# Soft mixture of experts: logits kept in PSUM, the batch maximum subtracted by a matmul, the experts' product in column groups, the sums of weights moved to GpSimd

## The chip, the cores and the metric

The kernel is one program on one NeuronCore of a Trainium2 chip. It runs four blocks of a transformer-like model one after the other. The metric is the device time of one execution in microseconds (us). The changed kernel touches only the second stage of the program, the soft mixture of experts of block L1.

## The reference: what is computed

The input of the stage is `x`, 16 batches of 256 tokens with 128 features, normalised. There are 64 experts with 32 slots each, 2048 slots in all.

```python
logits = jnp.einsum('bmd,dnp->bmnp', x, phi)
dispatch = jax.nn.softmax(logits, axis=0)                       # over the 16 batches
combine = jax.nn.softmax(logits.reshape(bsz, m, n * p), axis=-1) # over the 2048 slots
slots = jnp.einsum('bmd,bmnp->bnpd', x, dispatch)
y = jnp.einsum('bnpd,nde->bnpe', slots, W) + b[None, :, None, :]
out = jnp.einsum('bnpd,bmnp->bmd', y, combine)
```

All of it is float32. The stage ends with a layer norm of `out`, added to the residual.

## The kernel before

The 2048 slots are cut into 16 units `q` of 128 slots (4 experts). In a unit the logits are computed for the first 128 tokens of every batch (`mt` = 0) and then for the second 128 (`mt` = 1): each time 16 batches x 128 slots, 2048 numbers in each of 128 partitions, which is four PSUM banks. Two chains share the program: chain 0 takes the even units and owns PSUM banks 0 to 3, chain 1 takes the odd units and owns banks 4 to 7. So the first part of one unit (logits and softmaxes, the *new* unit below) lies beside the second part of the one before it (slots, experts, output: the *old* unit).

The code of one unit before, engine by engine:

- TensorE, `pe_unit`: 16 logit matmuls for each `mt` (L1636), 32 matmuls for the slots (L1649), 4 matmuls of 512 columns for the experts' product (L1659), whose result comes out transposed, so 16 transposes follow (L1666); then, in four rounds, 8 transposes of the combine weights (L1677) and 8 output matmuls (L1686).
- VectorE, `dve_unit`: half of the copies out of PSUM (L283); for each `mt` the maximum over the batches (L1745, elements 512 bytes apart), its subtraction from the logits (L1747), the maximum over the slots (L1748) with its running update (L1752 to L1757), the sum over the batches (L1760), its reciprocal (L1762), and the running sum of the weights (L1767, L1769); then the output is rescaled and added up (L1795).
- ScalarE, `act_unit`: the other copies (L279), one exponential of 2048 elements for the dispatch weights (L1699), 16 exponentials of 128 elements for the combine weights, each with its sum (L1706), and the experts' bias (L1718).
- GpSimd, `pool_unit`: the dispatch weights times the reciprocal (L1807), 2048 elements for each `mt`.

Every engine executes its instructions strictly in the order in which they are written. The order comes from `together`: each unit is a generator that yields at marked points, `together` runs one step of each chain in turn, chain 0 ahead of chain 1, and chain 1 starts `LAG2` steps late. Before, a unit has 19 steps and `LAG2` is 9. Nothing else (no due time, no planner) sets the order. An engine that waits for one chain also holds up everything of the other chain that stands behind it.

Of the kernel before, what the change touches and what calls it, by code (L numbers as in the profile page):

```python
# [19 lines left out]
LAG1, LAG2, LAG3 = 1, 9, 1  # L20


def layout(pieces):
    at, off = {}, 0
    for name, n in pieces:
# [9 lines left out]
WB, NB = layout([("phi", 2048), ("W", 8192)])  # L35
# [8 lines left out]
                 ("convb", 2), ("dpar", 2), ("mb", 64), ("dt", 18), ("al", 18),  # L44
# [114 lines left out]
def build(nc, tables, wa, wb, wc, wd, wm, wi, ve, co, step, xin, out):  # L159
    ctx = ExitStack()  # L160
    with ctx:
# [1435 lines left out]
        def views2(c, mt):  # L1597
            L, D = c.M[:, 2048 * mt:2048 * mt + 2048], c.M[:, 4096 + 2048 * mt:6144 + 2048 * mt]
            return {"L3": L.rearrange("p (b s) -> p b s", b=16), "Ls": L.rearrange("p (b s) -> p s b", b=16),
                    "D": D, "D3": D.rearrange("p (b s) -> p b s", b=16), "Ds": D.rearrange("p (b s) -> p s b", b=16),  # L1600
                    "SL": LN[:, 28672 + 2048 * c.n:30720 + 2048 * c.n].rearrange("p (b s) -> p b s", b=16),
                    "yt": c.M[:, 4096:6144].rearrange("p (b s) -> p b s", b=16),
                    "ym": c.M[:, 6144:8192].rearrange("p (b e) -> p b e", b=16),
                    "eT": [wAB[:, 4096 + 1024 * c.n + 512 * i:4608 + 1024 * c.n + 512 * i] for i in range(2)],
                    "mb": c.x.unsqueeze(1).to_broadcast([128, 16, 128]),
                    "tm": c.r[:, mt, 0:16], "al": c.r[:, mt, 16:32], "rs": c.r[:, mt, 32:48], "nm": c.r[:, mt, 48:64]}

# [18 lines left out]

        def pe_unit(pe, c, q):
            v, k = views2(c, 0), ("smoe", q)
            side = [c.A, c.D]
            for mt in range(2):  # L1630
                pe.wait_dma(got_phi)
                for g in range(4):
                    ps = c.bank(pe, g, side[g % 2], (k, mt, "L", g))
                    for i in range(4):
                        t = 2 * (4 * g + i) + mt
                        ins = pe.e.matmul(ps[:, i * 128:(i + 1) * 128], XTA[:, t * 128:(t + 1) * 128],  # L1636
                                          phi[:, q * 128:(q + 1) * 128], start=True, stop=True)
                    ins.then_inc(*c.P.inc((k, mt, "logit", g)))
                yield
                yield  # L1640
                yield
                yield
            for mt in range(2):
                pe.wait_ge(c.G, (k, mt, "disp"))
            for g in range(4):
                ps = c.bank(pe, g, side[g % 2], (k, "SL", g))
# [7 lines left out]
            pe.wait_dma(got_w[q % 4], 16 * (1 + q // 4))  # L1654
            for i in range(4):
                ps = c.bank(pe, i, c.A, (k, "yt", i))
                pe.wait_ge(c.A, (k, "SL", 2))
                pe.wait_ge(c.D, (k, "SL", 3))
                pe.e.matmul(ps[:, :].rearrange("p (b s) -> p b s", b=16), W[:, i * 128:(i + 1) * 128],  # L1659
                            v["SL"][:, :, i * 32:(i + 1) * 32], start=True, stop=True).then_inc(*c.P.inc((k, "W", i)))  # L1660
            yield
            pe.wait_ge(c.A, (k, "yt", 3))
            for g in range(4):
                ps = c.bank(pe, g, side[g % 2], (k, "ym", g))
                for i in range(4):
# [3 lines left out]
            for m in range(2):  # L1669
                E3 = views2(c, m)["L3"]  # L1670
                pe.wait_ge(c.A, (k, m, "E"))
                for gp in range(2):
                    for n in range(2):
                        g = 2 * gp + n
                        ps = c.bank(pe, n, side[n], (k, m, "eT", g))
                        for i in range(4):
                            ins = pe.e.transpose(ps[:, i * 128:(i + 1) * 128], E3[:, 4 * g + i, :], ident)  # L1677
# [761 lines left out]
```

## Time and profile before

| | us |
|---|---|
| median of three timed runs (4387.03 to 4397.41) | 4389.7 |
| the profiled execution | 4400.12 |
| its span, first to last instruction | 4398.3 |
| soft mixture, first logit matmul to last output addition | about 1002 (1557.1 to 2559.5) |
| one unit in the steady part of that stage | 61.5 |

The profiled execution lies 10.4 us over the median. The clock granted to TensorE was 0.815 of full speed over the span. The busy time of an engine is an average over the whole program; the stage in question is read in its own window and, because its units repeat, in one period.

### The profile page before, as it was taken

To read this page: it belongs to the slowest core of one execution; us is meant where nothing else is said; L and a number is where in the kernel's file an instruction comes from. 1 tells how busy PE (TensorE), PEld (TensorE's weight loads), DVE (VectorE), ACT (ScalarE), POOL (GpSimd) and SP (SyncE) were. 2 spreads that over 40 slices of the span, in tenths; PEclk is the share of its full clock that TensorE was granted. 3 is DMA by queue.
4 is the path that set the end of the run, shared out by engine and by line. 5 is a ranking of instruction groups with operands and counts; after the bars stand their busy time and mean duration, and the time that the engine had idled before them with its cause. 6 is when DMAs were issued, how large, how long until landed. Compare 5 with 4: busy or idle time off the path is not lost.

```text
span 4398.3 us, 76295 instructions
## 1 busy us (share of the span) xinstructions
PE 3182.1 (72%) x31950; PEld 2564.5 (58%) x31950; DVE 2744.7 (62%) x7257; ACT 1488.6 (34%) x3359; POOL 451.8 (10%) x381
## 2 busy tenths in 40 slices
PE   6777778776877746656656558697677789586888
PEld 4556656455665635555555547485566667474577
DVE  7645445755545577787777865746756665765344
ACT  3232333332332234444434425332334432241321
POOL 1100000100000011111111110212001111101000
PEclk9787788878877867777777779898799989697975
DMA  2000000000000000000000000000000000001000
GB/s 74 1 1 1 1 1 1 1 1 1 1 1 1 16 29 6 6 3 5 6 6 1 1 10 3 1 1 1 2 2 2 2 1 1 1 3 39 0 3 17
DMA packets 13542, 27.97 MB, mean 6 GB/s; under 512 B 784, under 2 KB 9232, under 8 KB 12688
## 3 DMA queue, kind: packets, MB, share of 16 engines
q1 hardware_dynamic: 13200, 23.10, 1.5%
q8 instruction: 253, 4.15, 0.4%
q14 instruction: 89, 0.73, 0.1%
HBM read 21.00 MB, written 2.10 MB: 5 GB/s over the span
## 4 chain that ended last, share of the span: by engine, by line
PE 53%; DVE 39%; issue 3%; POOL 3%; ACT 2%; DMA 0%; SPq 0%; POOLq 0%; DVEq 0%; ACTq 0%
PE ps L306 6%; PE ps L363 4%; DVE LN L252 4%; PE ps L1649 3%; PE ps L450 3%; DVE RS L231 3%; PE ps L1172 3%; PE ps L297 3%; DVE M L1745 3%; DVE M L1760 3%; DVE M L466 2%; PE ps L271 2%; PE ps L1956 2%; PE ps L704 2%; PE ps L366 2%
## 5 line engine op out<-in xcount | busy, mean ns | idle before, releaser
L279 ACT COPY LN<-ps 128x512 f32<-128x512 f32 (+6 forms) x432 | 227.5, 529 | 959.4 <-PE ps L271 223.9
L466 DVE TENSOR_REDUCE M<-ps 128x6 f32<-128x768 f32 x384 | 364.0, 956 | 226.5 <-PE ps L450 94.8
L271 PE MATMUL ps<-cons,LN 128*128 128x128 f32 x672 | 142.4, 353 | 499.3 <-DVE LN L252 294.4
L259 POOL TENSOR_TENSOR RS<-RS,MISC 128x4 f32<-128x4 f32 x216 | 220.1, 1019 | 2477.9 <-DVE RS L243 1906.2
L271 PEld LDWEIGHTS ps<-cons,LN 128*128 128x128 f32 x672 | 94.6, 176 | 601.2 <-DVE LN L252 308.8
L1686 PE MATMUL ps<-LN,wAB 128*128 128x128 f32 x1024 | 182.2, 348 | 286.5 <-ACT wAB L279 266.3
L1686 PEld LDWEIGHTS ps<-LN,wAB 128*128 128x128 f32 x1024 | 169.6, 257 | 296.3 <-issue 146.2
L363 PE MATMUL ps<-LN 32*128 32x256 f32 x1536 | 287.1, 449 | 62.6 <-DVE LN L502 38.6
L366 PE MATMUL ps<-LN 32*128 32x256 f32 x1536 | 325.6, 505 | 1.3 <-DVE M L466 1.3
L283 DVE COPY LN<-ps 128x512 f32<-128x512 f32 x144 | 97.9, 689 | 324.8 <-PE ps L1649 124.1
L523 ACT ACTIVATE LN<-ps 128x768 f32<-128x768 f32 x192 | 155.6, 810 | 246.2 <-PE ps L450 140.4
L1649 PE MATMUL ps<-LN 128*128 128x128 f32 x1024 | 145.6, 314 | 118.3 <-POOL LN L1807 118.3
L513 ACT ACTIVATE LN<-ps 128x768 f32<-128x768 f32 x192 | 155.7, 811 | 222.6 <-PE ps L353 177.5
L1807 POOL TENSOR_TENSOR LN<-LN,M 128x2048 f32<-128x2048 f32 x32 | 144.6, 4520 | 830.2 <-DVE M L1762 830.2
L316 ACT ACTIVATE LN<-ps,vecs 128x512 f32<-128x512 f32 x160 | 109.7, 687 | 335.1 <-PE ps L297 335.1
L1649 PEld LDWEIGHTS ps<-LN 128*128 128x128 f32 x1024 | 143.0, 229 | 121.7 <-POOL LN L1807 121.7
L306 PE MATMUL ps<-wAB,LN 128*128 128x128 f32 x1536 | 195.5, 290 | 4.8 <-DVE LN L1338 4.0
L1706 ACT ACTIVATE LN<-LN,RS 128x128 f32<-128x128 f32 x512 | 197.5, 387 | 3.2 <-DVE RS L1757 1.1
L306 PEld LDWEIGHTS ps<-wAB,LN 128*128 128x128 f32 x1536 | 192.0, 207 | 8.5 <-DVE LN L1338 6.3
L363 PEld LDWEIGHTS ps<-LN 32*128 32x128 f32 x1536 | 126.9, 195 | 118.7 <-issue 59.7
L373 PEld LDWEIGHTS ps<-LN 32*128 32x128 f32 x1536 | 180.0, 226 | 15.3 <-issue 0.4
L297 PE MATMUL ps<-LN,wAB 128*128 128x512 f32 x384 | 180.9, 610 | 0.0
(314 smaller groups left out, 7768.2 us busy)
## 6 DMA issues: line engine op xcount, KB each, us to landing
wAB<-wb SPq DMA_DIRECT2D x16, 256.0 KB, 2.7
LN<-wd SPq DMA_DIRECT2D x8, 512.0 KB, 6.8
wAB<-wa SPq DMA_DIRECT2D x1, 3840.0 KB, 16.2
wCs<-wc SPq DMA_DIRECT2D x1, 2336.0 KB, 10.5
XA<-xin SPq DMA_DIRECT2D x8, 256.0 KB, 7.7
y<-XA SPq DMA_DIRECT2D x8, 256.0 KB, 2.3
wAB<-wb SPq DMA_DIRECT2D x1, 1024.0 KB, 4.8
wAB<-wm SPq DMA_DIRECT2D x1, 1024.0 KB, 5.1
```

What stands on the lines that cost most here:

```text
L259: pool.e.tensor_tensor(c.r[:, 40:44], c.r[:, 36:40], mhalf, ALU.pow).then_inc(*c.G.inc((k, "rstd")))
L271: ins = pe.e.transpose(ps[:, n * 128:(n + 1) * 128], src[:, n, :], ident)
L279: act.e.copy(dst, ps).then_inc(*c.A.inc(named(k, done)))
L297: pe.e.matmul(ps[:, :], w1[:, j * 128:(j + 1) * 128], xT, start=True, stop=True).then_inc(*c.P.inc((k, "up", j)))
L306: ins = pe.e.matmul(ps[:, t * 128:(t + 1) * 128], h3[:, j, t * 128:(t + 1) * 128], w2[:, j, :], start=j == 0, stop=j == nh - 1)
L363: pe.e.matmul(psum[n][:, 0:256], qt.ka[rows[j], o:o + 128], qt.qa[rows[j], o:o + 256], start=True, stop=False)
L366: pe.e.matmul(psum[n][:, 128:384], qs.qa[rows[j], o + 128:o + 256], qs.ka[rows[j], o:o + 256], start=True, stop=False)
L373: pe.e.matmul(psum[n][:, 0:128], qs.qa[rows[j], o:o + 128], qs.ka[rows[j], o:o + 128], start=False, stop=False)
L466: return dve.e.tensor_reduce(cols[:, 2 - 2 * h:4 - 2 * h, :, q.at], src, X_AX, ALU.max, negate=True)
L1649: ins = pe.e.matmul(ps[:, i * 128:(i + 1) * 128], XN4[:, 4 * g + i, mt, :], views2(c, mt)["D3"][:, 4 * g + i, :], start=mt == 0, stop=mt == 1)
L1686: ins = pe.e.matmul(ps[:, i * 128:(i + 1) * 128], v["eT"][n][:, i * 128:(i + 1) * 128], v["ym"][:, 4 * g + i, :], start=True, stop=True)
L1706: ins = act.e.activation(v["L3"][:, b, :], v["L3"][:, b, :], ACT.Exp, bias=v["nm"][:, b:b + 1], accum_out=v["rs"][:, b:b + 1])
```

## The change

For each `mt`, ScalarE and VectorE no longer copy the logits out of PSUM. VectorE takes both maxima from PSUM (L1770 over the slots, L1787 over the batches, negated). ScalarE computes the combine weights from PSUM first (L1722). Then TensorE adds the negated batch maximum to the logits in PSUM, as an identity matmul of 512 columns for each bank (L1648), and ScalarE takes the dispatch exponential from PSUM (L1728). The next logits of the unit wait for that, since they need the same banks.

The experts' product is turned round: 64 matmuls of 128 columns with 32 columns of weights each, four of them side by side in the four column groups (L1694). Its result needs no transposes. VectorE adds the bias, which is now loaded with the weights, on the way out of PSUM (L1818). All copies of slots and of transposed weights are ScalarE's (L279, L1733). The running sums of the weights go from VectorE to GpSimd (L1852, L1854). Transposes of a round are issued one round ahead of the output matmuls that use them. A unit has 15 steps now and `LAG2` is 7.

```diff
-LAG1, LAG2, LAG3 = 1, 9, 1
+LAG1, LAG2, LAG3 = 1, 7, 1
...
+        def pe_logits(pe, c, k, q, mt):
+            pe.wait_dma(got_phi)
+            for g in range(4):
+                ps = c.bank(pe, g, c.A, (k, mt, "D"))
+                for i in range(4):
+                    t = 2 * (4 * g + i) + mt
+                    ins = pe.e.matmul(ps[:, i * 128:(i + 1) * 128], XTA[:, t * 128:(t + 1) * 128],
+                                      phi[:, q * 128:(q + 1) * 128], start=i == 0, stop=i == 3)
+            ins.then_inc(*c.P.inc((k, mt, "logit")))
+
+        def pe_less_max(pe, c, k, mt):
+
+            pe.wait_ge(c.D, (k, mt, "nmb"))
+            pe.wait_ge(c.D, (k, mt, "tm"))
+            pe.wait_ge(c.A, (k, mt, "E"))
+            for g in range(4):
+                ins = pe.e.matmul(c.ps[g].rearrange("p (b s) -> p b s", b=4), ident, views2(c, mt)["mb4"], start=False,
+                                  stop=True, skip_group_check=True)
+            ins.then_inc(*c.P.inc((k, mt, "less")))
...
         def pe_unit(pe, c, q):
...
+            pe_logits(pe, c, k, q, 0)
+            yield
+            yield
+            yield
+            pe_less_max(pe, c, k, 0)
+            pe_logits(pe, c, k, q, 1)
+            yield
+            yield
+            yield
+            pe_less_max(pe, c, k, 1)
+            yield
+            yield
...
             for g in range(4):
-                ps = c.bank(pe, g, side[g % 2], (k, "ym", g))
-                for i in range(4):
-                    ins = pe.e.transpose(ps[:, i * 128:(i + 1) * 128], v["yt"][:, 4 * g + i, :], ident)
-                ins.then_inc(*c.P.inc((k, "yt_tr", g)))
...
+                ps = c.bank(pe, g, c.D, (k, "ym", g))
+                pe.wait_ge(c.A, (k, "SL", g))
+                for b in range(4):
+                    for i in range(4):
+                        ins = pe.e.matmul(ps[32 * i:32 * i + 32, b * 128:(b + 1) * 128],
+                                          v["SL"][:, 4 * g + b, i * 32:(i + 1) * 32], W[:, i * 128:(i + 1) * 128],
+                                          start=True, stop=True)
+                ins.then_inc(*c.P.inc((k, "W", g)))
+            yield
+            pe_e_tr(pe, c, k, 0)
+            yield
+            for r in range(4):
+                if r < 3:
+                    pe_e_tr(pe, c, k, r + 1)
...
+        def act_weights(act, c, k, q, mt):
+            v = views2(c, mt)
+            if q:
+                act.wait_ge(c.D, (k, mt, "al"))
+                act.e.activation(v["al"], v["al"], ACT.Exp).then_inc(*c.A.inc((k, mt, "alexp")))
+            act.wait_ge(c.D, (k, mt, "nmb"))
+            for b in range(16):
+                ins = act.e.activation(v["E3"][:, b, :], logits(c)[:, 128 * b:128 * b + 128], ACT.Exp,
+                                       bias=v["nm"][:, b:b + 1], accum_out=v["rs"][:, b:b + 1])
+            ins.then_inc(*c.A.inc((k, mt, "E")))
+
+        def act_dispatch(act, c, k, mt):
+            act.wait_ge(c.P, (k, mt, "less"))
+            act.e.activation(views2(c, mt)["D"], logits(c), ACT.Exp).then_inc(*c.A.inc((k, mt, "D")))
...
+        def dve_batch(dve, c, k, q, mt):
+            if mt or q > 1:
+                dve.wait_ge(c.G, (k, 0, "disp") if mt else (("smoe", q - 2), 1, "disp"))
+            dve.e.tensor_reduce(c.x, logits(c).rearrange("p (b s) -> p s b", b=16), X_AX, ALU.max, negate=True).then_inc(
+                *c.D.inc((k, mt, "nmb")))
+
+        def dve_sums(dve, c, k, mt):
+            dve.wait_ge(c.A, (k, mt, "D"))
+            dve.e.tensor_reduce(c.x, views2(c, mt)["Ds"], X_AX, ALU.add).then_inc(*c.D.inc())
+            dve.wait_ge(c.D)
+            dve.e.reciprocal(c.x, c.x).then_inc(*c.D.inc((k, mt, "m1")))
...
+            dve_maxima(dve, c, k, q, 0)
+            dve_batch(dve, c, k, q, 0)
+            yield
+            yield
+            yield
+            dve_sums(dve, c, k, 0)
+            dve_maxima(dve, c, k, q, 1)
+            dve_batch(dve, c, k, q, 1)
+            yield
+            yield
+            yield
+            dve_sums(dve, c, k, 1)
...
+            for g in range(4):
+                dve.wait_ge(c.P, (k, "W", g))
+                dve.e.tensor_tensor(v["ym"][:, 4 * g:4 * g + 4, :], v4(c.ps[g]), bias, ALU.add).then_inc(
+                    *c.D.inc((k, "ym", g)))
...
                 pool.wait_ge(c.D, (k, mt, "m1"))
                 pool.e.tensor_tensor(v["D3"], v["D3"], v["mb"], ALU.mult).then_inc(*c.G.inc((k, mt, "disp")))
-                yield
...
+                ls = LS[:, mt, :]
+                pool.wait_ge(c.A, (k, mt, "E"))
+                if q:
+                    pool.wait_ge(GD[(q - 1) % 2], (before, mt, "ls"))
+                    pool.e.tensor_tensor(ls, ls, v["al"], ALU.mult).then_inc(*c.G.inc())
+                    pool.wait_ge(c.G)
+                    pool.e.tensor_tensor(ls, ls, v["rs"], ALU.add).then_inc(*c.G.inc((k, mt, "ls")))
```

TensorE's order in one steady period, before: slots of the old unit (L1649), an output round of the old unit, the experts' product (L1659), logits of the new unit (L1636), the transposes back (L1666), and the rounds of transposes (L1677) and output matmuls (L1686) with the second logits among them.

```order
L1649 MATMUL ps<-LN 128x128 x32
L1686 MATMUL ps<-LN,wAB 128x128 x8
L1659 MATMUL ps<-LN,wAB 128x512 x4
L1636 MATMUL ps<-wAB,LN 128x128 x16
L1666 MATMUL ps<-cons,LN 128x128 x16
L1677 MATMUL ps<-cons,LN 128x128 x8
L1686 MATMUL ps<-LN,wAB 128x128 x8
L1677 MATMUL ps<-cons,LN 128x128 x8
L1636 MATMUL ps<-wAB,LN 128x128 x16
```

The same place now. L1683 are the slots, L1694 the experts' product, L1660 the transposes of the combine weights and L1710 the output matmuls of the old unit; L1648 is the subtraction and L1638 the logits of the new unit.

```order
L1638 MATMUL ps<-wAB,LN 128x128 x16
L1683 MATMUL ps<-LN 128x128 x32
L1694 MATMUL ps<-wAB,LN 32x128 x64
L1660 MATMUL ps<-cons,LN 128x128 x8
L1648 MATMUL ps<-M,cons 128x512 x4
L1638 MATMUL ps<-wAB,LN 128x128 x16
L1660 MATMUL ps<-cons,LN 128x128 x8
L1710 MATMUL ps<-LN 128x128 x8
L1660 MATMUL ps<-cons,LN 128x128 x8
L1710 MATMUL ps<-LN 128x128 x8
```

The new unit's second logits (the lower L1638) stand behind its first subtraction (L1648), and the first output matmuls of the old unit (the upper L1710) behind both.

VectorE's order before: sum over the batches of the new unit (L1760), an output round of the old unit (L1795), the running sum (L1767), copies (L283), and then the maximum over the batches of the new unit (L1745).

```order
L1760 TENSOR_REDUCE M<-LN 128x128
L1762 RECIPROCAL M<-M 128x128
L1795 SCALAR_TENSOR_TENSOR LN<-LN,RS,ps 128x128 x8
L1767 TENSOR_TENSOR MISC<-MISC,RS 128x16
L1769 TENSOR_TENSOR MISC<-MISC,RS 128x16
L283 COPY wAB<-ps 128x512
L283 COPY LN<-ps 128x512 x2
L1795 SCALAR_TENSOR_TENSOR LN<-LN,RS,ps 128x128 x8
L283 COPY LN<-ps 128x512 x4
L1745 TENSOR_REDUCE M<-LN 128x128
```

VectorE's order now: bias (L1818) and first output round (L1836) of the old unit, then, of the new unit, the first sum over the batches (L1792), the second maxima over the slots (L1770 to L1782) and over the batches (L1787), and then three output rounds of the old unit.

```order
L1818 TENSOR_TENSOR LN<-ps,wAB 128x512 x4
L1836 SCALAR_TENSOR_TENSOR LN<-LN,RS,ps 128x128 x8
L1792 TENSOR_REDUCE M<-LN 128x128
L1794 RECIPROCAL M<-M 128x128
L1770 TENSOR_REDUCE RS<-ps 128x16
L1775 TENSOR_TENSOR RS<-RS,MISC 128x16
L1779 TENSOR_TENSOR RS<-MISC,RS 128x16
L1781 COPY MISC<-RS 128x16
L1782 TENSOR_SCALAR RS<-RS 128x16
L1787 TENSOR_REDUCE M<-ps 128x128
L1836 SCALAR_TENSOR_TENSOR LN<-LN,RS,ps 128x128 x24
L1792 TENSOR_REDUCE M<-LN 128x128
```

The output round that stood between the sum (L1762) and the next batch maximum (L1745) has moved: one round stands ahead of the sum, the others behind the batch maximum (L1787), and only the maximum over the slots is left between.

ScalarE's order before, from the slots' copies (the upper L279) on, with the experts' bias (L1718), the dispatch exponential (L1699) and the combine weights (L1706):

```order
L279 COPY LN<-ps 128x512 x2
L1718 ACTIVATE LN<-ps,vecs 128x16x32 x4
L279 COPY LN<-ps 128x512 x4
L1699 ACTIVATE LN<-LN 128x2048
L279 COPY wAB<-ps 128x512
L1703 ACTIVATE RS<-RS 128x16
L1706 ACTIVATE LN,RS<-LN,RS 128x128 x16
```

And now, from the dispatch exponential that ends a half (L1728) to the next one (L279 copies the slots, L1733 the transposed weights):

```order
L1728 ACTIVATE LN<-ps 128x2048
L279 COPY LN<-ps 128x512 x4
L1719 ACTIVATE RS<-RS 128x16
L1722 ACTIVATE LN,RS<-ps,RS 128x128 x16
L1733 COPY LN<-ps 128x512 x2
L1728 ACTIVATE LN<-ps 128x2048
```

The combine weights of the new unit (L1722) stand right behind the copies of the old unit's slots, and ahead of the dispatch exponential of the same logits.

## Rows read from the trace of the kernel before

**Rows 1.** The page: busy time of each engine over the span.

```profile
PE 3182.1 (72%) x31950; PEld 2564.5 (58%) x31950; DVE 2744.7 (62%) x7257; ACT 1488.6 (34%) x3359; POOL 451.8 (10%) x381
```

**Rows 2.** Windows: stretch, its length, busy time of each engine, granted clock, DMA.

```profile
2077.00:2203.00 126.00, 75.35 (x511) 69.72 (x509) 98.76 (x143) 51.98 (x168) 18.09 (x4) 0.78 0.02 5
1852.30:1855.90 3.60, 3.60 (x17) 3.60 (x18) 0.74 (x2) 0.00 (x0) 0.00 (x0) 0.50 0.00 0
1855.90:1861.30 5.40, 5.40 (x50) 5.40 (x50) 0.69 (x1) 1.17 (x2) 0.00 (x0) 1.00 0.00 0
```

**Rows 3.** Chain of waits, one period: start, us, engine, tile and line.

```profile
1843.03 3.62 DVE M L1760
1846.66 0.96 DVE M L1762
1847.70 4.51 POOL LN L1807
1852.30 9.11 PE ps L1649 x64
...
1861.40 1.79 PE ps L1686 x16
1863.19 3.44 PE ps L1659 x8
1866.63 3.57 PE ps L1636 x32
1870.20 1.76 PE ps L1666 x16
...
1886.56 1.98 DVE LN L1795 x8
...
1909.25 4.52 POOL LN L1807
```

**Rows 4.** Groups of the stage, window 1557:2560: busy and mean ns, idle before.

```profile
L1745 DVE TENSOR_REDUCE M<-LN 128x128 f32<-128x2048 f32 x32 | 114.4, 3575 | 0.2
L1767 DVE TENSOR_TENSOR MISC<-MISC,RS 128x16 f32<-128x16 f32 x30 | 81.2, 2706 | 0.0
L1748 DVE TENSOR_REDUCE RS<-LN 128x16 f32<-128x2048 f32 x32 | 72.9, 2278 | 0.0
L1699 ACT ACTIVATE LN<-LN 128x2048 f32<-128x2048 f32 x32 | 61.1, 1909 | 277.7 <-DVE LN L1747 277.7
L1769 DVE TENSOR_TENSOR MISC<-MISC,RS 128x16 f32<-128x16 f32 x30 | 5.2, 175 | 1.0
```

**Rows 5.** Groups by form, whole span: ScalarE with and without bias; VectorE from PSUM.

```profile
L314 ACT ACTIVATE LN<-ps 128x512 f32<-128x512 f32 x64 | 38.2, 597 | 70.2 <-PE ps L297 70.2
L316 ACT ACTIVATE LN<-ps,vecs 128x512 f32<-128x512 f32 x160 | 109.7, 687 | 335.1 <-PE ps L297 335.1
L916 ACT COPY LN<-ps 128x128 f32<-128x128 f32 x64 | 17.0, 266 | 43.4 <-PE ps L646 43.4
L466 DVE TENSOR_REDUCE M<-ps 128x6 f32<-128x768 f32 x384 | 364.0, 956 | 226.5 <-PE ps L450 94.8 <-PE ps L353 87.3 <-PE ps L440 42.2
```

**Rows 6.** Timeline of ScalarE: start, us, instruction; first two weights, then the copy after them.

```profile
1842.47 0.40 ACT L1706 ACTIVATE LN<-LN,RS 128x128 f32<-128x128 f32 x1
1842.77 0.19 ACT L1706 ACTIVATION_READ_ACCUMULATOR LN<-LN,RS 128x1 f32 x1
...
1848.64 0.56 ACT L279 COPY wAB<-ps 128x512 f32<-128x512 f32 x1
```

**Rows 7.** Timeline of TensorE, matmuls in column groups in the scan of block L3.

```profile
2864.28 0.64 PE L1193 MATMUL ps<-wAB,LN 128*32 128x128 f32 x16
```

**Rows 8.** Timeline of the stage's ends: first logits and slots, last slots and step.

```profile
1557.12 9.88 PE L1636 MATMUL ps<-wAB,LN 128*128 128x128 f32 x64 [1.29 <-ACT LN L279]
1600.83 10.20 PE L1649 MATMUL ps<-LN 128*128 128x128 f32 x64 [33.83 <-POOL LN L1807]
...
2528.40 8.98 PE L1649 MATMUL ps<-LN 128*128 128x128 f32 x64 [5.73 <-POOL LN L1807]
2559.47 0.35 DVE L2203 RECIPROCAL MISC<-MISC 128x32 f32<-128x32 f32 x1
```

More of the change, by code:

```diff
@@ L1653, in pe_unit @@
             W = wAB[:, 2048 + 512 * (q % 4):2560 + 512 * (q % 4)]
[L1654 to L1660, printed above, removed]
@@ L1714, in act_unit @@
             yield
[L1715 to L1720 removed]
             yield
[L1722 to L1723 removed]
+            act.wait_ge(c.P, (k, "W", 3))
@@ new lines, in dve_unit @@
+            for g in range(4):
+                dve.wait_ge(c.P, (k, "W", g))
+                dve.e.tensor_tensor(v["ym"][:, 4 * g:4 * g + 4, :], v4(c.ps[g]), bias, ALU.add).then_inc(
+                    *c.D.inc((k, "ym", g)))
+            yield
+            yield
+            for r in range(4):
+                m = r // 2
+                al = views2(c, m)["al"]
+                if q:
+                    dve.wait_ge(c.A, (k, m, "alexp"))
+                for n in range(2):
+                    g = 2 * (r % 2) + n
+                    dve.wait_ge(c.P, (k, r, "po", n))
+                    if q == 0:
+                        ins = dve.e.tensor_copy(YA[:, 4 * g:4 * g + 4, m, :], v4(c.ps[2 + n]))
+                    else:
+                        dve.wait_ge(other, (before, r, "ya", n))
+                        for b in range(4 * g, 4 * g + 4):
+                            i = b % 4
+                            ins = dve.e.scalar_tensor_tensor(YA[:, b, m, :], YA[:, b, m, :], al[:, b:b + 1],
+                                                             c.ps[2 + n][:, i * 128:(i + 1) * 128], ALU.mult, ALU.add)
+                    ins.then_inc(*c.D.inc((k, r, "ya", n)))
+                yield
@@ L1735, in dve_unit, with pool_unit @@
+        def pool_unit(pool, c, q):
+            k, before = ("smoe", q), ("smoe", q - 1)
+            yield from idle(4)
             for mt in range(2):
                 v = views2(c, mt)
-                for g in (1, 3):
-                    dve_copy(dve, c, k, v["L3"][:, 4 * g:4 * g + 4, :], v4(c.ps[g]), (mt, "logit", g), (mt, "L", g))
-                yield
-                tm, al, mr, ls = v["tm"], v["al"], MR[:, mt, :], LS[:, mt, :]
-                dve.wait_ge(c.A, (k, mt, "L", 2))
-                if mt or q > 1:
-                    dve.wait_ge(c.G, (k, 0, "disp") if mt else (("smoe", q - 2), 1, "disp"))
@@ L1808, in pool_unit @@
                 yield
-                yield
-            yield from idle(11)
+                yield from idle(2 if mt == 0 else 7)
         def dve_out(dve, c, g):
```

230 lines of the change are left out of this document (87 added, 143 removed).

## The prediction

> **What bounds the kernel now.** I read the busy shares first [rows 1]: no engine is full over the program, so the averages decide nothing. The change lies in the soft mixture, so I read that stage in its window. Two units take 126 us there, and VectorE is busy for 98.8 us of them, TensorE for 75.4, ScalarE for 52.0 and GpSimd for 18.1 [rows 2]. VectorE leads, but is not full. The chain of waits shows why [rows 3]: in one period it runs over VectorE's sum and reciprocal, GpSimd's multiplication, TensorE's slots and experts' product and back to VectorE. From one multiplication of the second half (1847.70) to the next (1909.25) a unit takes 61.5 us. From the first slots (1600.83) to the last (2528.40) there are 15 periods [rows 8]: 927.6 / 15 = 61.84 us. The head, first logits to first slots, is 43.7 us, and the tail, last slots to the reciprocal that follows the last output, is 31.1 us. These three pieces are the stage: 1002.4 us.
>
> So the stage is bound by a loop through all engines in their written order. Busy time taken from VectorE is worth only what it shortens on that loop.
>
> **What goes and comes, in busy time.** On VectorE a unit loses two subtractions, four copies of logits, two of slots, two of results, four of transposed weights, and two pairs of running sums; it gains four additions of the bias in place of copies. That is well over 10 us of 49 a unit. I count none of it as a gain by itself: it must be seen on the loop. What decides is the new order, so I walk one period of the changed kernel. "New" is the unit in its first part and "old" the one in its second; t = 0 is the end of the second subtraction of the unit that then becomes old.
>
> Prices of the walk:
> - Reading 2048 elements in order for a maximum: 2.28 us from SBUF [rows 4]. From PSUM 768 elements take 0.956 us [rows 5], which is the same rate, so 2.28 us too.
> - The maximum over the batches with elements 512 bytes apart: 3.575 us from SBUF. From PSUM no row shows it. The bounds are 2.28 us (no loss from the distance) and 3.575 us, with nothing that excludes more; I take 3.55, the row of the same pattern, and keep 2.28.
> - A combine weight: 16 of them take 1848.64 - 1842.47 = 6.17 us, 0.385 each [rows 6]. They now read PSUM. Without a bias ScalarE takes 597 ns for 512 elements from PSUM, with a bias from SBUF 687 [rows 5]: so most of the cheapness of PSUM goes to the bias operand. An instruction with bias costs 687 - 512/1.2 = 260 ns over its elements from PSUM; L1706 (387 ns mean) has 387 - 107 = 280 from SBUF. I take 0.02 us less each: 16 x 0.365 = 5.84 us. The lower bound is the copy of 128 elements from PSUM, 266 ns [rows 5], 0.12 less each: 4.3 us. The upper is 6.17.
> - A dispatch exponential of 2048 elements: 1.91 us [rows 4], the same from PSUM.
> - A subtraction: 4 matmuls of 512 columns, which the trace shows as 8 records. L1659 is the same work, 3.44 us [rows 3], and 0.16 until VectorE or ScalarE sees its end.
> - The experts' product: 64 matmuls in column groups, 128 records. L1193 has 16 such records in 0.58 us [rows 7], so 4.6 us. It takes the place of 3.44 + 1.76 us (L1659, L1666) and of ScalarE's bias between them. If the groups did not overlap, each record would cost the 0.111 us of L1636 (3.57 / 32), and the product 14.3 us.
>
> The Trainium skill has a figure for the weights: "VectorE: DVE Perf Modes", section on the TRN2 errata, gives ScalarE 224 cycles over the elements from SBUF and 172 from PSUM, 43 ns less; by it the 16 weights would be 5.5 us, an estimate, where the rows on the bias give 5.84.
>
> **The walk.**
> 1. TensorE's last output round of the leaving unit: its first half is in PSUM at 1.05, VectorE adds it up in about 2.06 (the 1.98 of L1795 in [rows 3] with its end): 3.15.
> 2. VectorE's second sum and reciprocal, 3.6 + 1.0 [rows 3]: 7.8. It stands behind that round in its order.
> 3. GpSimd 4.5: 12.4.
> 4. Slots 9.1 [rows 3]: 21.5. TensorE has stood idle since about 5.4 (the new logits are done by then), and the slots start at clock 0.50 for 3.6 us, as before [rows 2]. The new maxima on VectorE are done at about 16.5, but ScalarE has the slots' copies ahead of the new weights.
> 5. Last copy of slots, 22.2. Small exponential, then the first 16 weights, 5.84: 28.3. Beside them TensorE does the product (to 26.1) and the first transposes (to 27.0); so those are hidden, with 1.3 us to spare.
> 6. First subtraction, 3.6: 31.9. 7. First dispatch exponential, 1.9: 33.8.
> 8. Second logits 3.57, one set of transposes 0.9, first half of the first output round 1.06: 39.35. VectorE has had the exponentials since 33.8, but the old unit's output round stands ahead of its sum: 5.5 us of waiting that the new order makes.
> 9. Output round 2.06: 41.4. 10. First sum and reciprocal 4.6: 46.0. 11. GpSimd 4.6: 50.6.
> 12. The second batch maximum writes the tile that GpSimd reads and waits for it; only the maximum over the slots (2.28) lies beside GpSimd's 4.5. Before, an output round, a running sum and copies stood there. Four small operations, 0.65, and the batch maximum, 3.55: 54.85.
> 13. Second 16 weights 5.9: 60.8. 14. Second subtraction 3.5: 64.4. The output rounds in between (TensorE slow after 12 us idle) end at about 59 and are hidden.
>
> The period is 64.4 us against 61.84: 2.55 more, x 15 = +38 us.
>
> On step 12 a rule bears. L1767 takes 2706 ns while L1769, of the same size, takes 175 [rows 4]: it stands for the rest of GpSimd's multiplication. The Trainium skill, "SBUF — State Buffer", section "Who interferes with whom", says why: a VectorE instruction with two SBUF inputs cannot run beside a GpSimd one that reads SBUF, a reduction can. By it the trace agrees, and L1775 inherits L1767's stall: moving the sums to GpSimd frees no time there, and the four small operations fall behind GpSimd's end instead of before it, 0.65 us. Without that rule step 12 would be 50.6 + 3.55 = 54.2, and the period 63.8.
>
> **Head and tail.** Head: logits 6.3 (slow clock), maxima 2.5 + 3.55, weights 5.95, subtraction 5.3 (slow start), exponential 2.1, sum 4.6, GpSimd 4.6 (the second maxima wait for its end), 0.3 + 3.55, 5.95, 5.3, 2.1, 4.6, 4.6: 61.3 us, against 43.7: +17.6. Before, exponential and weights ran beside VectorE's maxima and sums; now they stand in one line. Tail: slots 9.0, product to 13.8, transposes and copy to 16.1, then rounds of 2.7, the last added up at about 26.5, against 31.1: -4.6.
>
> Sum: 38.3 + 17.6 - 4.6 = +51 us on the profiled execution's 4400.1, so 4451; that execution lies 10.4 us over the median of 4389.7, so **4441 us** on the runs' own scale, 1.2% slower. The weights' DMA is doubled in number, but is waited for four units ahead; its price is nothing.
>
> **Rivals.**
> - *PSUM is cheap to read.* It decides on two rows: batch maximum 2.28 and weights 4.3 to 4.4 us. Period: step 5 falls to 27.0 (TensorE's own work, -1.3), step 12 by 1.27, step 13 by 1.5: 60.3. That is -1.5 x 15 = -23, head 17.6 - 5.5 = +12, tail -4.6: -15 us, 4375 us, faster by 0.3%. It turns faster from a period of about 61.3 down. For it speaks the 266 ns copy; against it the 687 ns of every activation with bias, and that L1745 pays 57% over L1748 for its pattern.
> - *One of the two prices is cheap*: -20 to -30 us from the forecast, 4405 to 4420; with small gains in the handing over, about the same as before.
> - *The clock falls in the short gaps.* TensorE idles for about 2 us ahead of the second logits and of the second subtraction. If it drops to 0.50 there as it does ahead of the slots, each costs about 1.8 us: +3.6 x 15 = 54, 4495 us. Rows show no gap of that length; the known drops followed longer ones.
> - *The column groups don't overlap.* The product ends at 35.8, with transposes 36.7 in place of 28.3: +8.4 x 15 and +9.7 in the tail, about 4577 us. Rows 7 speak against it.
>
> **How the numbers follow.** Forecast 0.5, cheap PSUM or another gain on the same side 0.24, one cheap price 0.13, clock 0.1, no overlap 0.03. Taking the likeliest, 4441 us, its own range is 4415 to 4470. For 8 in 10 I reach down to the cheap case and up to the clock's: 4370 to 4498. A measurement of this kernel can tell about 0.3% (13 us) from no change. Faster by more than that: 0.24. Within it: 0.14. Slower: 0.62.
>
> **What would show it.** The period between slots (L1683) at about 64.4 us; VectorE idle for some 5 us ahead of L1836 of the first round and again ahead of L1792 and L1818; its busy time per unit down to 32 or 33 us; L1787 at 3.5 us or 2.3; L1722 at 367 ns or near 270; L1775 at over 2 us; L1694's 128 records in 4.6 us; first slots 61 us after the first logits. The prediction is wrong if L1836 of the first round does not stand ahead of L1792's release, if ScalarE's weights start before the slots' copies are due, or if the period is under 61.8 us.

## The result and the profile after

| us | before | after |
|---|---|---|
| median of the timed runs (four each) | 4393.3 (4387.03 to 4397.41) | 4473.6 (4470.53 to 4477.47) |
| the profiled execution, its span | 4400.12, 4398.3 | 4477.47, 4475.7 |
| the stage, first logits to the reciprocal | 1002.4 | 1070.2 |
| everything else in the span | 3395.9 | 3405.5 |

The ratio is 1.0184, 95% interval 1.0167 to 1.0202: the kernel became 80 us slower. Forecast were 4441 us, likeliest between 4415 and 4470, and a wider range of 4370 to 4498: the measured time lies 3.6 us above the narrow range and inside the wide one.

The page of the changed kernel, busy time as in [rows 1], and then its windows, columns as in [rows 2]:

```profile
PE 3287.5 (73%) x33870; PEld 2600.6 (58%) x33870; DVE 2535.4 (57%) x7035; ACT 1421.7 (32%) x3295; POOL 463.2 (10%) x443
```

```profile
2019.08:2148.80 129.72, 84.74 (x737) 71.23 (x737) 69.67 (x105) 43.54 (x160) 19.59 (x13) 0.82 0.02 6
```

VectorE lost 209 us of busy time over the program, 29 in two units (98.76 to 69.67), and the two units still take 129.7 us in place of 123 (2 x 61.5). No engine fills its time. So the written order is the bound, more than before.

The chain of waits of one period answers to [rows 3]:

```profile
2014.48 4.50 POOL LN L1847
2019.08 8.98 PE ps L1683 x64
2028.09 0.59 ACT LN L279
2028.79 3.53 ACT LN L1722 x21
2032.35 2.02 ACT LN L1722 x11
2034.51 3.69 PE ps L1648 x8
2038.22 1.89 ACT LN L1728
2040.15 3.84 PE ps L1638 x32
...
2045.79 2.15 DVE LN L1836 x8
2047.95 3.59 DVE M L1792
2051.56 0.96 DVE M L1794
2052.60 4.49 POOL LN L1847
2057.57 21.72 issue
2079.32 4.50 POOL LN L1847
```

Every step of the new unit stands in one line: slots of the old unit, copies, weights, subtraction, exponential, logits, the old unit's output round, sum, GpSimd. From 2014.48 to 2079.32 are 64.84 us. The chain view cannot follow the second half ("issue 21.72"), the timeline can. First VectorE there, then TensorE:

```profile
2052.62 2.29 DVE L1770 TENSOR_REDUCE RS<-ps 128x16 f32<-128x2048 f32 x1
2054.95 2.17 DVE L1775 TENSOR_TENSOR RS<-RS,MISC 128x16 f32<-128x16 f32 x1
...
2057.59 2.28 DVE L1787 TENSOR_REDUCE M<-ps 128x128 f32<-128x2048 f32 x1
```

```profile
2060.95 3.78 PE L1710 MATMUL ps<-LN 128*128 128x128 f32 x16 [10.77 <-DVE LN L1836]
2065.73 5.88 PE L1648 MATMUL ps<-M,cons 128*128 128x512 f32 x8 [1.00 <-ACT LN L1722]
```

The windows say at which clock these two ran (the last but one figures are the granted clock, the DMA share and GB/s): 0.50 is 1.2 GHz, 1.00 would be 2.4 GHz.

```profile
2060.95:2064.70 3.75, 3.75 (x16) 3.48 (x16) 2.11 (x8) 3.75 (x24) 0.00 (x0) 0.50 0.00 0
2065.70:2068.70 3.00, 2.97 (x4) 1.45 (x5) 0.19 (x1) 0.85 (x2) 0.00 (x0) 0.50 0.00 0
2068.70:2071.60 2.90, 2.90 (x7) 1.15 (x7) 0.00 (x0) 0.00 (x0) 0.00 (x0) 0.74 0.00 0
```

TensorE had idled 10.77 us, did the third output round at 0.50, and began the second subtraction 1.00 us later, still at 0.50. It took 5.88 us; the first one, at full clock, 3.69.

The groups by form give the prices ([rows 4] and [rows 5] of before), and the timeline the stage's ends ([rows 8]):

```profile
L1787 DVE TENSOR_REDUCE M<-ps 128x128 f32<-128x2048 f32 x32 | 72.9, 2279 | 0.0
L1775 DVE TENSOR_TENSOR RS<-RS,MISC 128x16 f32<-128x16 f32 x30 | 66.7, 2224 | 1.0
L1722 ACT ACTIVATE LN<-ps,RS 128x128 f32<-128x128 f32 x512 | 179.1, 406 | 46.6 <-DVE M L1787 46.5
L1836 DVE SCALAR_TENSOR_TENSOR LN<-LN,RS,ps 128x128 f32<-128x128 f32 x480 | 130.4, 341 | 305.5 <-PE ps L1710 305.5
```

```profile
2027.98 3.70 PE L1694 MATMUL ps<-wAB,LN 128*32 128x128 f32 x128
...
2628.48 0.35 DVE L2251 RECIPROCAL MISC<-MISC 128x32 f32<-128x32 f32 x1
```

First logits are at 1558.26, first slots at 1618.08, last slots at 2602.68. Against [rows 8]: the head is 59.8 us (43.7 before, +16.1), the 15 periods 984.6 (927.6, +57.0), the tail 25.8 (31.1, -5.3). That is +67.8 in the stage. The other 9.6 us of the profiled difference of 77.4 lie in parts of the program that the change does not touch. In the ten kernels below, the same parts take from 3384.2 to 3394.9 us, less than in either of these two, so the 9.6 us are not a price that every kernel with the change pays. The granted clock differs there between the two executions. Here is one stretch of 540 us in a later stage, in the kernel before and in the changed one (68.5 us later, since the stage has ended 69 us later):

```profile
2960.00:3500.00 540.00, 408.15 (x6961) 333.01 (x6960) 347.74 (x980) 201.38 (x329) 54.47 (x60) 0.89 0.01 2
```

```profile
3028.50:3568.50 540.00, 412.22 (x6885) 335.05 (x6884) 336.86 (x926) 196.45 (x322) 49.40 (x56) 0.85 0.01 2
```

0.89 against 0.85 for the same code, with 76 matmul records fewer done in the same time. Why the clock falls otherwise there was not tried. For each kernel below I give the stage's own time beside the median for that reason; it is the better measure of what an edit did.

### The profile page after: what moved, and what is told of

The parts are those of the page before. It is cut to its first block, busy times and chain, and to the rows that moved or that the text cites. A ratio compares the mean times of both kernels' runs of the same rounds, so it can differ in the third digit from the quotient of the medians.

```text
span 4475.7 us, 79922 instructions
## 1 busy us (share of the span) xinstructions
PE 3287.5 (73%) x33870; PEld 2600.6 (58%) x33870; DVE 2535.4 (57%) x7035; ACT 1421.7 (32%) x3295; POOL 463.2 (10%) x443
## 4 chain that ended last, share of the span: by engine, by line
PE 52%; DVE 28%; issue 11%; ACT 5%; POOL 4%; DMA 0%; SPq 0%; POOLq 0%; DVEq 0%; ACTq 0%
PE ps L306 6%; PE ps L363 4%; DVE LN L252 4%; PE ps L450 3%; POOL LN L1847 3%; PE ps L1683 3%; DVE RS L231 3%; PE ps L1172 3%; PE ps L297 3%; DVE M L466 2%; PE ps L2004 2%; PE ps L271 2%; ACT LN L1722 2%; PE ps L366 2%; PE ps L704 2%
## 5 line engine op out<-in xcount | busy, mean ns | idle before, releaser
L279 ACT COPY LN<-ps 128x512 f32<-128x512 f32 (+4 forms) x368 | 190.3, 520 | 1021.2 <-PE ps L1683 277.2
L1836 DVE SCALAR_TENSOR_TENSOR LN<-LN,RS,ps 128x128 f32<-128x128 f32 x480 | 130.4, 341 | 305.5 <-PE ps L1710 305.5
L1710 PE MATMUL ps<-LN 128*128 128x128 f32 x1024 | 152.5, 312 | 161.6 <-DVE LN L1836 151.8
L1710 PEld LDWEIGHTS ps<-LN 128*128 128x128 f32 x1024 | 145.0, 224 | 172.7 <-DVE LN L1836 155.4
L1683 PE MATMUL ps<-LN 128*128 128x128 f32 x1024 | 145.9, 314 | 114.9 <-POOL LN L1847 114.9
L1683 PEld LDWEIGHTS ps<-LN 128*128 128x128 f32 x1024 | 143.3, 229 | 117.4 <-POOL LN L1847 117.4
L1648 PE MATMUL ps<-M,cons 128*128 128x512 f32 x256 | 157.0, 770 | 71.4 <-ACT LN L1722 71.4
L363 PEld LDWEIGHTS ps<-LN 32*128 32x128 f32 x1536 | 127.3, 196 | 119.2 <-issue 60.3
L1722 ACT ACTIVATE LN<-ps,RS 128x128 f32<-128x128 f32 x512 | 179.1, 406 | 46.6 <-DVE M L1787 46.5
```

Source lines behind the costliest of these rows:

```text
L279: act.e.copy(dst, ps).then_inc(*c.A.inc(named(k, done)))
L363: pe.e.matmul(psum[n][:, 0:256], qt.ka[rows[j], o:o + 128], qt.qa[rows[j], o:o + 256], start=True, stop=False)
L1683: ins = pe.e.matmul(ps[:, i * 128:(i + 1) * 128], XN4[:, 4 * g + i, mt, :], views2(c, mt)["D3"][:, 4 * g + i, :], start=mt == 0, stop=mt == 1)
L1710: ins = pe.e.matmul(ps[:, i * 128:(i + 1) * 128], v["eT"][2 * (r % 2) + n][:, i * 128:(i + 1) * 128], v["ym"][:, 4 * g + i, :], start=True ...
L1722: ins = act.e.activation(v["E3"][:, b, :], logits(c)[:, 128 * b:128 * b + 128], ACT.Exp, bias=v["nm"][:, b:b + 1], accum_out=v["rs"][:, b: ...
```

## The experiments

Theory A was: the loss is the written order (the loop through all engines, with three places where something ready waits behind something else), plus TensorE's slow clock in the second subtraction. The rivals were that the line through PSUM itself sets the period, or the turned product, or the sums on GpSimd. The last column is the mean of the 15 periods, from GpSimd's second multiplication of the first unit to that of the last.

| kernel | median us | against before, 95% | stage us | mean period us |
|---|---|---|---|---|
| before | 4393 to 4399 | | 1002.4 | 61.84 |
| after | 4473.6 | 1.0184 (1.0167 to 1.0202) | 1070.2 | 65.64 |
| sum first | 4364.3 | 0.9918 (0.9903 to 0.9933) | 969.7 | 58.8 |
| TensorE kept busy | 4461.3 | 1.0134 (1.0117 to 1.0151) | 1071.7 | 65.6 |
| the same, longer | 4452.4 | 1.0135 (1.012 to 1.015) | 1062.4 | 65.1 |
| product only | 4383.1 | 0.996 (0.9946 to 0.9975) | 993.4 | 61.4 |
| own tile | 4404.2 | 1.002 (1.0001 to 1.0038) | 1015.8 | 62.0 |
| sums on VectorE | 4458.3 | 1.0148 (1.0132 to 1.0165) | 1068.8 | 65.4 |
| weights first | 4377.1 | 0.996 (0.9945 to 0.9975) | 987.0 | 60.0 |
| reordered | 4246.4 | 0.9664 (0.965 to 0.9679) | 857.1 | 51.3 |
| reordered more | 4268.9 | 0.9712 (0.9696 to 0.9728) | 876.1 | 52.7 |
| no subtraction | 4388.0 | 0.9985 (0.9976 to 0.9995) | 998.3 | 61.6 |

**Sum first.** VectorE's first sum ahead of the old unit's output round.

```diff
             yield
             yield
-            yield
             dve_sums(dve, c, k, 0)
+            yield
             dve_maxima(dve, c, k, q, 1)
```

> The changed kernel (4473.6 us), with one change of order on VectorE: the sum over the batches of the first half stands ahead of the old unit's first output round, not behind it. Theory A (the loop through all engines is bound by its written order): the sum starts when the exponential is done, at 33.5 instead of 41.1 us of the period; GpSimd is done at 42.6, the second batch maximum follows the second logits without a wait and ends at 46.4, the second weights end at 52.1, and the second subtraction at 56 to 58.4 instead of 64.85. Period 56 to 58.4, 15 of them 97 to 131 us less: 4345 to 4375 us. Theory B (the cost lies in the exponentials and subtractions that PSUM now puts in one line, whatever VectorE's order): at most 10 us less, 4463 to 4474 us.

4364.3 us, within A's bounds; B is excluded. The timeline of VectorE in this kernel:

```profile
2055.41 3.71 DVE L1792 TENSOR_REDUCE M<-LN 128x128 f32<-128x2048 f32 x1 [7.72 <-ACT LN L1728]
2059.16 0.95 DVE L1794 RECIPROCAL M<-M 128x128 f32<-128x128 f32 x1
2061.07 2.15 DVE L1836 SCALAR_TENSOR_TENSOR LN<-LN,RS,ps 128x128 f32<-128x128 f32 x8 [0.96 <-PE ps L1710]
2063.14 2.29 DVE L1770 TENSOR_REDUCE RS<-ps 128x16 f32<-128x2048 f32 x1
2065.46 0.18 DVE L1775 TENSOR_TENSOR RS<-RS,MISC 128x16 f32<-128x16 f32 x1
```

The sum now waits for the exponential (L1728) alone. GpSimd is done before L1775 comes, so this takes 0.18 us, not 2.17. The steady period is 58.04 us. Two swapped steps are worth 100 us of the stage; with them alone the change would have been a gain of 0.8%.

**TensorE kept busy, and the same longer.** The last set of transposes is repeated 12 times; in the second kernel also half of the third output round, four times.

```diff
-                for i in range(4):
+                for i in [j for _ in range(12 if r == 3 and k[1] < 15 else 1) for j in range(4)]:
                     ins = pe.e.transpose(ps[:, i * 128:(i + 1) * 128], E3[:, 8 * gp + 4 * n + i, :], ident)
...
-                    for i in range(4):
+                    for i in [j for _ in range(4 if (r, n) == (2, 1) and q < 15 else 1) for j in range(4)]:
                         ins = pe.e.matmul(ps[:, i * 128:(i + 1) * 128], v["eT"][2 * (r % 2) + n][:, i * 128:(i + 1) * 128],
```

> The changed kernel, in which TensorE repeats the last set of transposes of a unit 12 times (same inputs, same outputs; units 0 to 14), in the 10.8 us in which it stands idle ahead of the third output round. Theory A (the second subtraction is slow because TensorE comes out of that idle time at clock 0.50): the third round takes 1.95 instead of 3.78 us, the second subtraction 3.7 instead of 5.9, the period is 2.2 us shorter: 4440 us. Theory B (the subtraction is slow for another reason, such as reading PSUM beside VectorE or ScalarE): it still takes 5.9 us, 4474 us, or more if the repeated transposes get in the way.

> The kernel of the repeated transposes (4461.3 us), in which TensorE also repeats the second half of the third output round four times, so that the 2.6 us of idle time between that round and the second subtraction are filled too. In that kernel the clock was 1.00 until the round's end, stood idle 2.62 us, began the subtraction at 1.00 and fell to 0.50 inside it (5.37 us). Theory A (the clock falls because of the idle time close ahead, even a short one): the subtraction takes 3.7 us, the period falls from 64.8 to 63.1, 4436 us. Theory B (the fall has nothing to do with the gap; the subtraction itself, 4 matmuls with 8 records and only few weight loads, lets the clock go): it still takes 5.4 us, 4461 us.

Timeline of TensorE, first kernel, and below it the second:

```profile
2062.47 2.19 PE L1710 MATMUL ps<-LN 128*128 128x128 f32 x16 [1.28 <-DVE LN L1836]
2067.27 5.37 PE L1648 MATMUL ps<-M,cons 128*128 128x512 f32 x8 [2.62 <-ACT LN L1722]
```

```profile
2005.36 10.26 PE L1683 MATMUL ps<-LN 128*128 128x128 f32 x64 [6.95 <-POOL LN L1847]
2027.74 5.47 PE L1638 MATMUL ps<-wAB,LN 128*128 128x128 f32 x32 [1.97 <-ACT LN L1728]
2055.07 3.67 PE L1648 MATMUL ps<-M,cons 128*128 128x512 f32 x8
```

In the first, the output round ran at full clock as A said, but the subtraction started at full clock after a gap of 2.62 us and slowed down inside it: 5.37 us. In the second the subtraction is fast (3.67), and the slots (10.26 against 8.98) and the second logits (5.47 against 3.84) have become slow instead. The stage is 1.5 us longer in the first and 7.8 us shorter in the second; A's 33 and 37 us against the changed kernel did not come. The steady period stays at 64.85 us in the first. In the second it goes 63.4, 65.7, 65.3, 65.1, which is 64.85 on average; only one unit in four comes near A's 63.1, and the 7.8 us lie in the first three periods. So the slow clock did cost 2.2 us where it fell, but work added only to keep TensorE busy moved the slow stretch rather than removed it. The 12 us that the first median shows lie outside the stage. That the clock falls close behind the gap is shown; what exactly triggers it stays open.

**Product only.** The kernel before, with the experts' product in column groups and the bias on VectorE (`product` as in the change, the step of the transposes back left empty).

> The kernel before, with the experts' product alone turned round: 64 matmuls in column groups, bias added by VectorE, no transposes back; logits are still copied, the sums of weights stay on VectorE, LAG2 stays 9. Theory A (the product is a gain, and all of the loss comes from the logits in PSUM and their order): the first batch maximum starts about 1.1 us earlier in each period, and the tail loses about 2 us: 4373 us against 4393. Theory B (the four bias additions, all on VectorE, and the wait of all copies for VectorE are part of the loss): the same as before or slower, 4390 to 4420 us.

4383.1 us, stage -9.0: better than before, so A in sign, and in the stage half its size. Counted from the slots' end VectorE's first batch maximum does come about 1.1 us earlier, but the slots took 10.03 us in place of 9.11, since more of them ran at the low clock (granted 0.72 on average in place of 0.80):

```profile
1965.05 10.03 PE L1649 MATMUL ps<-LN 128*128 128x128 f32 x64 [4.73 <-POOL LN L1800]
```

So nothing is left of it in the steady period, 61.4 us here and in the kernel before. Of the 9.0 us, 7 lie in the first periods and 2 in head and tail. The turned product is no part of the loss, and its gain is small.

**Own tile.** The batch maximum in a tile of its own, and ahead of the maximum over the slots.

```diff
-                    "mb4": c.x.unsqueeze(1).to_broadcast([128, 4, 128]),
+                    "mb4": wAB[:, 4608 + 128 * c.n:4736 + 128 * c.n].unsqueeze(1).to_broadcast([128, 4, 128]),
...
-            dve_maxima(dve, c, k, q, 1)
             dve_batch(dve, c, k, q, 1)
+            dve_maxima(dve, c, k, q, 1)
```

> The changed kernel, with a tile of its own for the batch maximum, so that this no longer waits for GpSimd, and the batch maximum ahead of the maximum over the slots. Theory A (the second weights stand in line behind GpSimd, the four small operations and the batch maximum): both maxima lie beside GpSimd's 4.5 us, only the small operations stay behind it, and the second weights start about 2.0 us earlier in each period: 4443 us. Theory B (a reduction cannot run beside GpSimd either once it need not wait, so the two share the time): no gain, 4470 to 4478 us.

Besides, ScalarE's weights wait for the maximum over the slots, which now comes last, and the sum waits for GpSimd, whose input tile it overwrites. 4404.2 us, 54 us off the stage where A expected 30. VectorE and GpSimd in this kernel:

```profile
2024.04 2.23 DVE L1788 TENSOR_REDUCE wAB<-ps 128x128 f32<-128x2048 f32 x1
2026.31 2.29 DVE L1770 TENSOR_REDUCE RS<-ps 128x16 f32<-128x2048 f32 x1
2028.63 0.17 DVE L1775 TENSOR_TENSOR RS<-RS,MISC 128x16 f32<-128x16 f32 x1
```

```profile
2024.20 4.49 POOL L1850 TENSOR_TENSOR LN<-LN,M 128x2048 f32<-128x2048 f32 x1 [33.48 <-DVE M L1797]
```

Both maxima lie beside GpSimd's 4.49 us at their full speed, which excludes B, and the stall of L1775 is gone. The Trainium skill, "SBUF — State Buffer", section "Who interferes with whom", allows just this, and the trace agrees. A's 2.0 us a period make 30. Of the other 24 some 16 came by the clock: the second subtraction takes 5.43 us in one unit and 3.67 in the next, in place of 5.88 (periods of 62.6 and 60.3 us). The first three periods are 17 us shorter in all (60.1, 67.2 and 62.3); why they gained more than the others is not shown.

**Sums on VectorE.** The two instructions of L1852 and L1854 back on VectorE, behind L1782 and behind the second reciprocal.

> The changed kernel with the sums of weights back on VectorE, directly behind the maximum over the slots. Theory A (moving them to GpSimd saved only their own two short instructions, since the one that stalls behind GpSimd is now L1775): 0.4 us more in each period, 4479 us. Theory B (the move took a stall off VectorE): 2 us or more in each period, 4503 us or more.

The stage is 1.4 us shorter and the steady period 64.85 us, as in the changed kernel. B is excluded. A's 0.4 us a period did not show either; moving the sums of weights is worth nothing. The median's 15 us are again outside the stage.

**Weights first.** ScalarE's first weights ahead of the slots' copies, the first subtraction between slots and product.

```diff
             k = ("smoe", q)
-            yield
-            yield
             act_weights(act, c, k, q, 0)
...
             pe_logits(pe, c, k, q, 0)
             yield
-            yield
-            yield
             pe_less_max(pe, c, k, 0)
+            yield
+            yield
             pe_logits(pe, c, k, q, 1)
```

> The changed kernel with ScalarE's first weights ahead of the slots' copies, and the first subtraction between the slots and the product on TensorE; VectorE's order as in the changed kernel. Theory A (step 5 of the prediction: the weights wait for the slots' copies alone, while the maxima are done 6.9 us earlier): the first subtraction starts with the slots' end, 6.3 us earlier, but product and transposes now stand ahead of the second logits, which start about 3.8 us earlier; period 61, 4416 us. Theory B (the loop does not run over the first weights): no gain, 4470 us, or a loss by the later product.

4377.1 us, 83 us off the stage. The steady period is 58.2 in one unit of two or three (second subtraction at full clock, 3.67) and 61.3 to 61.4 in the others (5.3). A's 61 is the case with the slow subtraction; where TensorE is at full clock, the same order gives 3 us less.

**Reordered.** Own tile and weights first, and on VectorE the first sum with both second maxima ahead of the old unit's first output round.

> The changed kernel with its parts in another order, all at once: a tile of its own for the batch maximum, ScalarE's first weights ahead of the slots' copies, the first subtraction between slots and product, and on VectorE the first sum and both second maxima ahead of the old unit's first output round. Theory A (all of the loss is order): first weights end at 18.5 us of the period, first subtraction 25.2, first exponential 27.2, sum behind the bias 34.2, second maxima 38.8, second weights 45.0, second subtraction 48.8 to 51. Period 49 to 51 against 64.85: 15 x 14 to 16 = 210 to 240 us less, 4235 to 4265 us. Theory B (the line through PSUM, logits to maxima to weights to subtraction to exponential to the next logits, keeps the period near 58 whatever the order): 4350 to 4370 us.

4246.4 us: 3.4% faster than before, 5.1% faster than after (4246.4 / 4473.6 = 0.949). The steady period is 51.20, just above A's 49 to 51. Of the chain of waits:

```profile
2067.49 4.51 POOL LN L1850
2072.08 10.28 PE ps L1683 x64
2082.36 3.44 PE ps L1648 x8
2085.79 3.67 PE ps L1694 x128
...
2090.10 3.73 DVE M L1795
```

The subtraction follows the slots at once, with no copies or weights between. Both subtractions run at full clock, while the slots take 10.28 us in place of 8.98. B is excluded: the line through PSUM is the same as in the changed kernel, and it does not keep the period near 58.

**Reordered more.** Four further moves: the second logits directly behind the product, the second maxima ahead of the first sum, this sum behind two output rounds, and the second subtraction ahead of the third round.

> The reordered kernel (4246.4 us, period 51.2) with four more moves: second logits directly behind the product, both second maxima ahead of the first sum on VectorE, the first sum behind two of the old unit's output rounds, and the second subtraction with its exponential ahead of the third round. Theory A (the second half still waits for VectorE's first sum, 4.7 us, and for the third output round on TensorE, about 2 us): second weights end 1.7 us earlier, second subtraction follows them at once, the last multiplication starts 2.4 us earlier: period 48.8, 4210 us. Theory B (the period is now held by the first half: slots, first subtraction, product): no gain, 4240 to 4250 us.

4268.9 us, slower than without them: a miss of A, and outside B's 4240 to 4250 too. The steady period is 50.9 us in one unit and often 54.9 in the next, against 51.2. So the moves bring 0.3 us where the clock is kept, not the 2.4 forecast, and cost 3.7 us where it is not. In the long periods the next unit's logits wait for VectorE in the middle, the second part of them runs at low clock, and so does the first subtraction (TensorE's timeline):

```profile
2082.67 3.45 PE L1638 MATMUL ps<-wAB,LN 128*128 128x128 f32 x16 [2.56 <-DVE LN L1839]
2097.36 6.32 PE L1648 MATMUL ps<-wAB,cons 128*128 128x512 f32 x8 [3.60 <-ACT LN L1722]
```

In the short ones this subtraction takes 3.67 us. The second one takes 5.37 in every unit, against 3.60 in the reordered kernel. The four moves were not tried one by one.

**No subtraction.** It leaves the eight subtracting matmuls of a unit out.

```diff
-            for g in range(4):
-                ins = pe.e.matmul(c.ps[g].rearrange("p (b s) -> p b s", b=4), ident, views2(c, mt)["mb4"], start=False,
-                                  stop=True, skip_group_check=True)
...
-            act.wait_ge(c.P, (k, mt, "less"))
+            act.wait_ge(c.A)
```

> The changed kernel without the two subtractions on TensorE: the dispatch exponential takes the logits as they are, directly behind the weights; all waits of the two steps stay. Theory A (both subtractions stand in the line that sets the period, 3.85 us the first and 6.1 the second with its slow clock): period 54.9 against 64.85, 4315 us. Theory B (another line is close behind, such as the old unit's output rounds or the slots' copies, or the clock falls elsewhere instead): period 58 to 62, 4360 to 4430 us.

B: the steady period is 61.44 us, 3.4 less and not 9.9. The first subtraction gave nothing back. From the end of the first weights to the start of the sum are 13.5 us with it and 13.4 without, because the second logits now follow a gap of 4.56 us and run at low clock (6.62 us against 3.84), and the exponential stands behind two copies. The timelines of TensorE and VectorE:

```profile
2050.49 6.62 PE L1638 MATMUL ps<-wAB,LN 128*128 128x128 f32 x32 [4.56 <-ACT LN L1724]
```

```profile
2060.99 3.65 DVE L1788 TENSOR_REDUCE M<-LN 128x128 f32<-128x2048 f32 x1
```

The weights end at 2047.6, so the sum starts 13.4 us behind them; in the changed kernel they end at 2034.37 and the sum starts at 2047.87. All of the 3.4 us come from the second half. Of the 72 us that the stage is shorter, 60 lie in the periods (51 of them are the 3.4 of the steady period) and 12 in the head, 48.0 us against 59.8, where the line has nothing beside it.

## Why the prediction was right in sign and too low in size

- **What bounds it.** Right: VectorE's 209 us brought nothing. Its idle time ahead of the output rounds (L1836) is 305.5 us. VectorE is busy for 34.8 us in a unit (69.67 / 2), a little over the 32 or 33 forecast; the stall in L1775 (2.22 us each, twice a unit) is counted in it.
- **Steps 1 to 11.** With t = 0 at the end of the second subtraction, as in the prediction (2006.77 in the trace), they come out within 0.7 us: second sum and reciprocal 7.6 (7.8 forecast), slots begin 12.3 (12.4), end 21.3 (21.5), first weights end 27.6 (28.3), subtraction 31.4 (31.9), exponential 33.3 (33.8), output round added up 41.2 (41.4), GpSimd 45.8 to 50.3 (46.0 to 50.6). Each place where something ready waits is there; sum first, weights first and own tile each took one away and gained. Own tile confirms step 12's stall too.
- **Step 12, size wrong.** The batch maximum from PSUM takes 2.28 us, not 3.55. I took the SBUF row of the same pattern; the lower bound was right. It ends at 53.1, not 54.85.
- **Steps 5 and 13.** 16 weights take 5.48 us, counted as in [rows 6] up to the copy behind them, against 5.84 forecast. The Trainium skill's figure ("VectorE: DVE Perf Modes", section on the TRN2 errata) gave an estimate of 5.5; the trace agrees with it better than with my 5.84 from the rows on the bias. Second weights end at about 58.7 instead of 60.8. The single record (L1722) is longer than forecast, 406 ns against 367, but the records overlap.
- **Step 14 failed.** "Second subtraction 3.5: 64.4." It took 5.9 us. The sentence behind it says that TensorE is slow after 12 us of idle time, and charges this only to the output rounds, which are hidden, and not to the subtraction 1 us behind them. Steps 5 to 13 had gained 2.1 us, this one lost 2.55 with its handing over: 64.85 in place of 64.4, which makes +6.8 us over 15 periods. The near hit of the period is two errors that cancel. A small slip comes on top: the step's own terms, 54.85 + 5.9 + 3.5, make 64.25 and not 64.4.
- **15 equal periods, wrong.** The first three took 66.1, 72.7 and 67.8 us, 12 us over three of 64.85: in them small instructions that prepare the next stage stand between those of the units (among them two loads of ScalarE's tables, 1.28 us each, ahead of the first weights of the second period), and TensorE's clock is lower, 0.76 to 0.78 in place of 0.82:

```profile
1684.20:1757.00 72.80, 46.58 (x369) 38.48 (x370) 43.22 (x84) 29.99 (x102) 9.86 (x8) 0.76 0.02 5
```

Which share each of the two has was not measured. The 61.84 of before was a mean that held 5 us of the same kind; I set a steady walk against it. Steady against steady the forecast difference would have been 64.4 - 61.45 = 2.95 us, and 3.4 were measured.
- **Head and tail.** +16.1 against +17.6 (first slots 59.8 us behind the first logits, 61.3 forecast), and -5.3 against -4.6. Product 3.70 us against 4.6, hidden.
- **Nothing elsewhere, wrong.** 9.6 us lie in unchanged parts.
- **The sum:** forecast +51.3; measured in the stage +67.8 = 51.3 + 6.8 (steady period) + 11.9 (first periods) - 1.5 (head) - 0.7 (tail); and 9.6 elsewhere.
- **The signs.** VectorE idles 13.4 us ahead of L1836 of the first round, 5.7 of them behind the exponential's end, and 7.4 ahead of L1818, but not at all ahead of L1792: there the idle time, 6.7 us, stands ahead of the output round in front of it. None of the three signs of a wrong prediction showed.
- **The rivals.** Of the two prices from PSUM only the maximum was cheap. That is the condition of the rival with one cheap price, but its 4405 to 4420 us did not come: the slow subtraction and the first periods put more on than the maximum took off. The clock rival was given 0.1, and was right at one of its two places: the second subtraction, 1.00 us behind the round before it, ran slow and cost 2.2 us, though the long gap of 10.77 us lies just ahead. The second logits, 1.97 us behind the first subtraction, ran at full clock (3.84). In the kernel of the longer repetition they were slow behind the same 1.97 us (5.47), so a chance of 0.1 was low. Column groups overlap.

## What to carry to other kernels

Where no engine is full, a change that frees an engine is worth nothing by itself: walk one period through all engines, and list each place at which something ready stands behind something else in the written order. Here swapping two steps turned a loss of 1.8% into a gain of 0.8%, and four such moves made it 3.4%. Four further moves took half a per cent away again, so each move needs its own walk. And when TensorE comes out of a long gap, charge the low clock to all that follows until the trace shows it risen, not to the first instruction only.

## What the runs showed of the hardware that I had not expected

- A maximum over float32 elements 512 bytes apart takes VectorE 3575 ns from SBUF [rows 4], but 2279 ns from PSUM, the same as in order (2264 to 2278).
- A chain of 16 exponentials of 128 elements with bias and sum takes 5.48 us from PSUM, 6.17 from SBUF [rows 6].
- 64 matmuls of 128 columns in four column groups take 3.70 us, 58 ns each (3.70 / 64).
- Matmuls repeated only to keep TensorE busy (clock 0.91 and 0.92 over the 15 periods in place of 0.81) moved its slow stretches; the steady period stayed at 64.85 us on average, and the stage took 1071.7 and 1062.4 us in place of 1070.2.
